# Output weights of rows 0 to 3 placed over dead keys and values, block 0 of the attention output placed over query weights, and two query jobs placed in stage one

## The edit

Three things are moved. First, the output weights of rows 0 to 3 lie over kT and vt of heads 0 to 3, and are loaded in four parts in slots 8 and 11 of heads 4 and 5. Second, block 0 of the attention output lies over wf and wq; its parts of heads 0 to 6 all go through memory and are loaded in slots 5 and 6 of head 7, and heads 4 to 6 are no longer written in place. The loads behind them (pieces of the blocks 1 to 3, then the weights wo[1], wo[2], wo[3]) take other slots. Third, the two query jobs of head 0, block 3, which filled slots 0 and 1 of the loop, are done in stage one, the first ahead of the job "CM", the second behind the "QP" jobs, and the first four score tiles wait each for the copy of their own bank only. The rope that follows is the twelfth to use the two buffers in turn.

```diff
     if _tb == 0:
         for _k in range(4):
             _job(("KP", _k), "a")
+_job(("Q", 0, 3, 0), "a")
 _job(("CM",), "v")
 for _tb in range(3):
     _job(("QP", 0, _tb), "v")
+_job(("Q", 0, 3, 1), "a")
 N_A = len(JOBS)
 
 
@@ -121,7 +123,7 @@
             return ("Q", h, 3, qt - 4)
         k = qt if qt < 4 else qt - 3 if 7 <= qt < 11 else None
     elif qt < 2:
-        return ("Q", h, 3, qt)
+        return ("Q", h, 3, qt) if h else None
     elif g == 0:
         k = j - 2
     elif j < 2:
@@ -200,7 +202,7 @@
 
 def kept(h, g):
 
-    return h == H - 1 or (g == 0 and h >= H // 2)
+    return h == H - 1
 
 
 def stores_before(h, g):
@@ -262,7 +264,8 @@
 for _s in range(NU):
     if rope_at(_s):
         ROPES.append(("q",) + rope_at(_s))
-R_A = 11
+R_A = 12
+LAST_A = [max(n for n in range(N_A) if BANK[n] == b) for b in range(4)]
 ROPE = {key: r for r, key in enumerate(ROPES)}
 
 
@@ -378,7 +381,7 @@
         cmn = over("cmn", T, BF16, "eg1")
 
         aoT = over("aoT", 3 * NCH * 512, BF16, "xnT")
-        ao_first = [over("aoT0a", 8 * 512, BF16, "kT", 8192), over("aoT0b", 8 * 512, BF16, "vt")]
+        ao_first = [over("aoT0a", 8 * 512, BF16, "wf"), over("aoT0b", 8 * 512, BF16, "wq")]
 
         def ao_chunk(tb, c):
 
@@ -387,7 +390,7 @@
             lo = ((tb - 1) * NCH + c) * 512
             return aoT[:, lo:lo + 512]
 
-        wo = [[over("wo0a", 4096, BF16, "wq"), over("wo0b", 4096, BF16, "wf")],
+        wo = [[over("wo0a", 4096, BF16, "kT", 8192), over("wo0b", 4096, BF16, "vt")],
               [over("wo1a", 4096, BF16, "xnT", 49152), over("wo1b", 4096, BF16, "xnT", 57344)],
               [over("wo2a", 4096, BF16, "kT"), over("wo2b", 4096, BF16, "vt", 8192)],
               [over("wo3a", 4096, BF16, "pt"), over("wo3b", 4096, BF16, "pt", 8192)]]
@@ -679,13 +682,17 @@
                     copied(gp, JOB[("OV", h, g, half)])
                     gp.dma_start(out=ao_dram[g][:, 2 * h + half, :],
                                  in_=ao[half][:]).then_inc(d_ao[half], 16)
-                if s >= NU:
-                    if s == NU:
-                        gp.wait_ge(p_job, JOB[("F", NCH - 1, 3)] + 1)
-                    if s == NU + 4:
-                        gp.wait_ge(p_s, NU)
-                        gp.wait_ge(p_job, JOB[("OV", H - 1, 3, 1)] + 1)
-                    load_wo(1 + (s - NU) // 4, (s - NU) % 4)
+                if s in (NU, NU + 1):
+                    load_heads(3, s - NU)
+                if s == NU + 2:
+                    gp.wait_ge(p_job, JOB[("F", NCH - 1, 3)] + 1)
+                if NU + 2 <= s < NU + 6:
+                    load_wo(1, s - NU - 2)
+                if s == NU + 6:
+                    gp.wait_ge(p_s, NU)
+                    gp.wait_ge(p_job, JOB[("OV", H - 1, 3, 1)] + 1)
+                if NU + 6 <= s < NU + 10:
+                    load_wo(2, s - NU - 6)
                 if s >= NU:
                     continue
                 h, qt, _, _ = unit(s)
@@ -701,30 +708,32 @@
                         for k in range(3):
                             gp.wait_ge(d_ts[k], 16 * len([o for o in STORED if TERN_HOME[o] == k]))
                     gp.dma_start(out=tern[:], in_=tern_dram[2 * h + 2]).then_inc(d_tl, 16)
-                if h == H // 2 and qt == 8:
-
-                    gp.wait_ge(p_s, H // 2 * NT)
-                    gp.wait_ge(p_job, JOB[("OV", H // 2 - 1, 3, 1)] + 1)
+                if h in (4, 5) and qt in (8, 11):
+
+                    gp.wait_ge(p_s, 4 * NT)
+                    gp.wait_ge(p_job, JOB[("OV", 3, 3, 1)] + 1)
+                    load_wo(0, 2 * (h - 4) + (qt == 11))
+                if h == H - 1 and qt == 5:
+                    gp.wait_ge(v_q, 5 * NT)
                     for k in range(2):
-                        gp.wait_ge(d_ao[k], 16 * stores_before(H // 2, 0))
+                        gp.wait_ge(d_ao[k], 16 * stores_before(H - 1, 0))
                     gp.dma_start(out=ao_first[0][:].rearrange("p (c t) -> p c t", t=512),
                                  in_=ao_dram[0][:, 0:8, :]).then_inc(d_aoA[0], 16)
-                if h == H - 1 and qt in (5, 6):
-                    gp.wait_ge(v_q, 5 * NT)
-                    load_wo(0, qt - 3)
-                if h == H - 1 and qt in (6, 7):
+                if h == H - 1 and qt == 6:
                     gp.wait_ge(p_job, JOB[("Q", h, 3, 1)] + 1)
-                    load_wo(0, qt - 6)
-                pieces = {8: (1, 0), 9: (1, 1), 11: (2, 0), 12: (2, 1), 13: (3, 0), 14: (3, 1)}
+                    gp.dma_start(out=ao_first[1][:, 0:6 * 512].rearrange("p (c t) -> p c t", t=512),
+                                 in_=ao_dram[0][:, 8:14, :]).then_inc(d_aoA[0], 16)
+                pieces = {9: (1, 0), 10: (1, 1), 14: (2, 0), 15: (2, 1)}
                 if h == H - 1 and qt in pieces:
                     load_heads(*pieces[qt])
-            load_wo(3, 3)
             store_early(N_EARLY - 1)
             for n in range(48):
                 o, tb = 4 + n // 4, n % 4
                 gp.wait_ge(v_o, n + 1)
                 gp.dma_start(out=ap["OUTT"][o * 128:(o + 1) * 128, tb * 512:(tb + 1) * 512],
                              in_=yb[n % NYB][:]).then_inc(d_out[n % NYB], 16)
+                if n % 3 == 1 and n < 12:
+                    load_wo(3, n // 3)
 
 
         @block.tensor
@@ -827,6 +836,7 @@
             for tb in range(1, 3):
                 for half in range(2):
                     q_part(("Q", 0, tb, half), 0, NCH)
+            q_part(("Q", 0, 3, 0), 0, NCH)
             pe.wait_ge(v_cm, 2)
             o = open_job(JOB[("CM",)])
             for i, src in enumerate((cmx, cmn)):
@@ -837,12 +847,13 @@
             m.then_inc(p_job, 1)
             for tb in range(3):
                 qp_job(("QP", 0, tb))
+            q_part(("Q", 0, 3, 1), 0, NCH)
+
             def scores(u):
                 h, qt, g, j = unit(u)
                 kv = h // 4
-                if u == 0:
-                    for n in range(N_A - A_BANKS, N_A):
-                        copied(pe, n)
+                if u < 4:
+                    copied(pe, LAST_A[u])
                 if j == 0:
                     pe.wait_ge(v_rp, 4 * ROPE[("q", h, g)] + 4)
                 b0 = s_banks(u)[0] * 512
@@ -888,7 +899,7 @@
                 if key == E_LIST[0]:
                     pe.wait_ge(d_wo[0], 64)
                 if o == 0:
-                    pe.wait_ge(d_aoA[tb], 16 if tb == 0 else 32)
+                    pe.wait_ge(d_aoA[tb], 32)
                     copied(pe, JOB[("OV", H - 1, tb, 1)])
                 bank = open_job(n)
                 for c in range(c0, c1):
@@ -1224,7 +1235,7 @@
                     row_sum(8)
             row_sum(10)
 
-            for tb in range(3):
+            for tb in range(4):
                 for half in range(2):
                     pair_copy(("q", 0, tb), half)
                 if tb == 0:
```

## The computation

```python
H, KVH, DH, T, C = 8, 2, 256, 2048, 2048
xn = layernorm(x)
q, k, v = xn @ Wq, xn @ Wk, xn @ Wv           # 8 query heads, 2 key/value heads
q, k = rope(q), rope(k)                        # heads 0-3 use key/value head 0, 4-7 use head 1
P = softmax(causal(q @ k.T / 16))
G = softmax(causal((q[..., :3] @ dir_h) * (k[..., :3] @ dir_h)))
a = ((1 - hs_h) * P + hs_h * G) @ v            # per head h
ternary = where(W > thr, 1, where(W < -thr, -1, 0))   # thr = 0.7 * mean|row of W|
out = x + concat(a) @ Wo + xn @ ternary.T + bias
```

## Baseline

| | |
|---|---|
| time, median of 3 runs | 1192.56 us (1187.9 to 1197.13) |
| profiled execution | 1184.56 us, span 1183.0 us on its slowest core |
| busy: PE, DVE, ACT, POOL | 1064.8, 751.7, 541.2, 157.2 us |
| chain that ended last, by engine | PE 61%, DMA 15%, DVE 10%, issue 7%, SyncE's queue 4% |
| DMA over the span | 190.69 MB, mean 161 GB/s |
| PE busy in the six stretches of 20 us from 860 to 980 us | 12.12, 16.22, 16.28, 16.57, 6.02, 14.88 us |
| PE's two longest waits for a transpose after 840 us | 19.1 and 3.4 us |
| DMA transposes into pt, issue to landing, median, 860 to 1080 us | 16.4 us |

### Profiler output for the unedited kernel

How to read it: one execution, slowest core, us unless ns; L and a number is a source line. 1 busy time by engine, 2 the same in 40 slices (tenths; PEclk the granted TensorE clock), 3 DMA queues, 4 the chain that set the end, 5 groups by cost and what they waited for, 6 DMA issues and landing times.

```text
span 1183.0 us, 18545 instructions; the slowest of 8 cores (1166.1 to 1183.0 us)
## 1 busy us (share of the span) xinstructions
PE 1064.8 (90%) x5416; PEld 503.5 (43%) x5416; DVE 751.7 (64%) x1558; ACT 541.2 (46%) x1111; POOL 157.2 (13%) x288
## 2 busy tenths in 40 slices
PE   2699997899999999999999999999968839999996
PEld 1354443344444444444444444444424314444442
DVE  3668667688779779779678789889757501121111
ACT  2455532476576577576467567567545400000000
POOL 0100010111211211211101111211111102121111
PEclk9799998899999999999999999999989879999998
DMA  9887241969958958958977866866798988965441
GB/s 216 230 242 216 62 137 70 166 116 158 172 128 168 180 125 175 170 133 175 142 170 147 184 150 149 176 155 147 167 190 172 194 123 167 219 210 171 155 146 71
DMA packets 228002, 190.69 MB, mean 161 GB/s; under 512 B 184440, under 2 KB 184568, under 8 KB 225856
## 3 DMA queue, kind: packets, MB, share of 16 engines
q1 hardware_dynamic: 200112, 99.79, 42.4%
q0 software_dynamic: 27792, 89.70, 31.8%
HBM read 123.62 MB, written 42.76 MB: 141 GB/s over the span
## 4 chain that ended last, share of the span: by engine, by line
PE 61%; DMA 15%; DVE 10%; issue 7%; SPq 4%; ACT 1%; DVEq 0%; POOLq 0%; POOL 0%; ACTq 0%
PE ps_j L773 13%; PE ps_t L773 11%; DMA pt<-es 6%; PE ps_s L917 6%; PE ps_t L879 5%; PE ps_s L861 4%; PE ps_s L862 4%; PE ps_s L773 3%; PE ps_j L917 3%; PE ps_t L917 3%; PE ps_s L759 3%; DMA yb<-y_dram 2%; DVE nmx L1142 2%; PE ps_j L879 2%; DMA y_dram<-xy 2%
## 5 line engine op out<-in xcount | busy, mean ns | idle before, releaser
L1142 DVE TENSOR_REDUCE nmx<-ps_s 128x1 f32<-128x128 f32 (+15 forms) x128 | 164.9, 1288 | 63.3 <-PE ps_s L864 63.1
L1253 ACT ACTIVATE eg<-kpb,nmg,qp 128x128 bf16<-128x128 bf16 (+14 forms) x120 | 148.7, 1239 | 40.9 <-DVE es L1156 38.9
L861 PE MATMUL ps_s<-kT,qT 128*128 128x512 bf16 (+2 forms) x320 | 112.4, 351 | 30.8 <-ACT es L1266 27.8
L773 PE MATMUL ps_j<-xnT,qf 128*128 128x512 bf16 x528 | 121.0, 383 | 0.0
L1266 ACT ACTIVATE es<-ps_s,nmx 128x1024 bf16<-128x1024 f32 x64 | 71.2, 1113 | 99.6 <-DVE nmx L1142 69.2
L773 PE MATMUL ps_t<-xnT,qf 128*128 128x512 bf16 x496 | 112.1, 379 | 0.0
L773 PE MATMUL ps_j<-xnT,wq 128*128 128x512 bf16 x480 | 111.0, 386 | 0.0
L773 PE MATMUL ps_t<-xnT,wq 128*128 128x512 bf16 x480 | 111.0, 385 | 0.0
L862 PE MATMUL ps_s<-kT,qT 128*128 128x512 bf16 (+2 forms) x320 | 108.7, 351 | 0.0
L1271 ACT ACTIVATE es<-ps_s,nmx 128x128 bf16<-128x128 f32 (+3 forms) x64 | 47.3, 740 | 127.3 <-DVE nmx L1142 93.0
L1156 DVE TENSOR_TENSOR es<-es,eg 128x128 bf16<-128x128 bf16 (+15 forms) x128 | 92.9, 725 | 13.7 <-DVE es L1153 0.5
(11 more groups left out here) (224 smaller groups left out, 1724.4 us busy)
## 6 DMA issues: line engine op xcount, KB each, us to landing
xy<-XT SPq DMA_DIRECT2D x64, 256.0 KB, 3.9
y_dram<-xy POOLq DMA_DIRECT2D x64, 256.0 KB, 5.5
xt<-X SPq DMA_DIRECT2D x15, 1024.0 KB, 6.6
wf<-WF POOLq DMA_DIRECT2D x26, 512.0 KB, 8.1
yb<-y_dram SPq DMA_DIRECT2D x48, 256.0 KB, 4.4
OUTT<-yb POOLq DMA_DIRECT2D x48, 256.0 KB, 3.4
wq<-WQ POOLq DMA_DIRECT2D x32, 256.0 KB, 9.1
ao_dram<-ao POOLq DMA_DIRECT2D x50, 128.0 KB, 4.3
```

The source lines that it names most:

```text
L773: m = pe.matmul(o, weight(c), xnT[:, x:x + 512], start=c == 0, stop=c == NCH - 1)
L861: pe.matmul(o, q0, kT[:, k0:k0 + w], start=True, stop=False)
L1142: ve.reduce_max(nmx[s % 2][:], ps_s[:, b0:b0 + (s % NT + 1) * 128], AX.X, negate=True).then_inc(v_mx, 1)
L1253: ac.activation(e[:, 0:kl - 128], kpb[h % 2][:, 0:kl - 128], AF.Exp, bias=nmg[:, s:s + 1], scale=qp[:, s:s + 1], accum_out=sm[:, 3:4])
```

## Expected

TensorE is nearly always busy from 300 to 860 us, so time can only be won at its two gaps, the larger at head 7's end. 12 + 4 - 3 - 0.5 = 12.5 us, so about 1180 us, 8 in 10 between 1167 and 1192.

## On the chip

Faster: a run takes 0.53% less time than it did.

The changed kernel takes 1187.0 us in the median of 21 runs, against 1191.96 us of the kernel before in the same sitting. The ratio is 0.9947, with a 95% interval of 0.9923 to 0.9971. In a second sitting, on one chip beside another variant, it was 0.9928 (0.9905 to 0.9952). The change thus makes the kernel 0.5 to 0.7% faster, some 6 to 9 us. The profiled execution has a span of 1181.8 us on its slowest core (core 5).

What follows compares the result with a forecast made beforehand.

Steps and rivals of the forecast that it cites:

- The relief of the three waits: End of head 7: three waits for weight transposes shrink by an estimated 18 us, 12 us after PE work hides some.
- The 8 us off the last wait: Last transpose at head 7's end: 4 MB of later weights give way, though two head-output pieces now run beside it; 8 us.
- The first term: End of head 7, first of the three waits for transposes of the weights: an estimated 4 us off.
- the second, 6 us: End of head 7, second of the three waits for transposes of the weights: an estimated 6 us off.
- Stage one, 4 us: Stage one: two query jobs fill TensorE's 4.4 us wait for DVE's scans, one leaves the softmax chain's front; 4 us won.
- Heads 4 and 5, 3 us back, and 0.5 us of stores: Heads 4 and 5: 4 MB of weights share their queues, 0.75 MB of stores are added; 3 and 0.5 us subtracted.
- The output weights of rows 4 to 7, 0 to 3 us: Output weights of block 1 arrive closer to their use: an estimated 0 to 3 us, not in the sum.
- the stated way to a slower time: Block 1's weights, begun after the last transpose, come 15 us late while transposes hardly shorten: about 1200 us.

## Looking back

### Why the prediction was right in its range and wrong in its largest term

The forecast was 1180 us with a range of 1167 to 1192. The measured 1187.0 us lies in the range, but the gain was 5 us (0.5%, 0.7% in the second sitting) and not the 12.5 us (1.0%) of the sum. The range also held no change at all, and the likeliest outcome named, faster by over 1% (51%), did not come; a change within 1% had 40%. That the total is no further off is in part luck: one term came out larger than forecast and hid part of what another lost.

**Main cause.** The kernel became 0.5 to 0.7% faster, since 8.9 us came off slots 120 and 121 and 5.0 us off stage one (slots are counted 0 to 127 over the loop; stretches are means of the cores in one execution). Most of what relieving head 7 could bring was lost, because the change issues the loads of the attention output's block 3 (1.75 MB) beside the last transposes of the attention weights. TensorE's wait for those transposes rose from 18.5 to 24.3 us, and in another execution to 34.5 us. Without these loads it was 12.2 us. With the loads of blocks 2 and 3 put back to slots 11 to 14 of head 7, and everything else of the change kept, it was 3.2 us, and the kernel took 1173.22 us against 1193.22, a ratio of 0.984 where the change had 0.995 and 0.993. With block 2's loads alone put back the wait was 21.3 us and the ratio 0.997. So block 3's position decides: with block 2's loads early in both, it makes 21.3 or 3.2 us of the wait. Whether moving block 3's loads alone would do was not tried. Block 2's late loads are likely behind the 12.2 us that are left without block 3's, against 3.2.

**The relief of the three waits, 4, 6 and 8 us.** The prediction took these off three waits for transposes at the end of head 7, 18 us, of which it counted 12. The 8 us off the last wait are the step that failed. The prediction saw that the last two loads of head outputs now run beside the last transpose, and set against them 4 MB of output weights that move away. The last wait grew by 5.8 us instead. The first term was right in kind and undersized: slots 120 and 121 took 10.0 us where they had taken 18.9, so 8.9 us came off and not 4. Of the second, 6 us, little came: slots 122 to 127 took 36.8 us after 38.2. So 10.3 us were won in these slots, and 6.0 given back behind slot 127 (77.1 us to the end of rows 0 to 3's output jobs, 71.1 before): 4.3 us from the end of head 7 and not 12. That the weights left was worth something, as the wait of 12.2 us without block 3's loads lies below the 18.5 before, but the loads that took their place cost more.

**Stage one, 4 us.** The prediction let two query jobs fill TensorE's wait for VectorE's scan. Right in the amount: the scan left the chain, and slot 8 starts 5.0 us earlier (236.9 us, 241.8 before). But the second job did not leave the front of the softmax chain; it stands there for 5.29 us, just ahead of the first score maximum. With the jobs alone moved it was 3.6 us at slot 8 and a ratio of 0.9973 in the time, but with an interval of 0.9938 to 1.0008, which holds no change as well, so this part's share of the final time is not settled. The placement and the load order alone gave 0.9952 (0.9920 to 0.9984).

**Heads 4 and 5, 3 us back, and 0.5 us of stores.** The prediction charged these for the four loads of output weights that moved there and for added stores of head outputs. Right: slots 64 to 96 took 183.5 us after 180.7, and 179.9 without the four loads, the stores still made. Whether the finished kernel pays for it stays open, since without those loads its ratio was 0.9927, not told apart from the 0.9947 and 0.9928 with them.

**The output weights of rows 4 to 7, 0 to 3 us.** The prediction has them arrive closer to their use and leaves them out of its sum. They cost nothing: the matmuls of row 4 started 0.2 us after the start of the last matmul before them in both kernels. The weights did arrive closer to their use, 7.9 us ahead of it where it had been 18.8 (means of the cores). So the stated way to a slower time, these weights 15 us late, did not come about. The collision was another: the block loads held up the transposes.

The Trainium skill ("DMA: Bandwidth & Descriptors", section "Issuing engines are not separate DMA queues") says that transfers started by the scalar, sync or gpsimd engine end up on the same 16 DMA engines and interleave. The trace agrees: loads issued by GpSimd slow transposes issued by SyncE. The section adds that the sequencer's time to start a transfer is usually small beside the transfer itself. Here the issue of a transpose took 1.49 of the 5.6 us to its landing before the loads, and 20.45 of 27.3 us among them, so for a transpose under load the measurement decides against counting on it.

### What to carry to other kernels

When the transfers of a stretch are moved, ask of each of them which transfer it will now stand beside, and keep bulk loads away from the last transposes before a tail in which TensorE has nothing else to do. The same bytes cost less a few slots earlier, where jobs still lie between the wait and the end: here, against the changed kernel's first execution, they took 15.6 us more in slots 122 to 127 and gave back 21.8 us behind them. A change that wins in one wait and loses in another shows in the total as a small gain; a split by slots shows both at once.

### What the runs showed of the hardware that was not expected

The issue of a DMA transpose on SyncE's queue is itself held up when other transfers keep the DMA engines busy. Its median was 1.46 us from 560 to 740 us of the changed kernel, at a DMA share of 0.85. At the end of head 7, among the block loads and at a share of 1.20 to 1.24, it was 20.45 us on one core, and 21.26 followed by 18.59 us in another execution. A load issued just after or before the transpose delays the landing too: the last transpose was issued in 5.59 us and landed 26.8 us after its issue began, beside block 3's loads. Why the issue stretches so far, and more on some cores than on others (last waits of 22.1 to 49.0 us in one execution), was not isolated.

One execution can mislead about the size of a gain. The profiled ones have spans of 1165.2 us in the mean of the cores with the early loads, and of 1167.1 and 1181.8 us in the changed kernel, so the first pair shows 1.9 us. Over all executions that the ratios count, the mean of the cores was 1160.8 us with the early loads, and 1171.5 and 1173.9 us in the two sittings of the changed kernel. The gain is thus 10.7 to 13.1 us there too, in line with the 0.9 to 1.1% between the ratios; by this measure the first pair of traces was a long execution of the one kernel and a short one of the other.
